# A decoder layer on 8 cores: inverse root by logarithm and exponential on ScalarE, first scores in halves, last strip's transposes in two banks

**Profile.** The page is one execution under the profiler, slowest core; times in us unless marked ns, Lnnn a source line. Parts: engine busy times, 40 slices in busy tenths (PEclk is TensorE's granted clock), DMA queues, the critical chain, the costliest instruction groups (busy, mean ns, idle before and its releaser), DMA issues.

```text
span 95.0 us, 1865 instructions; the slowest of 8 cores (94.0 to 95.0 us)
## 1 busy us (share of the span) xinstructions
PE 81.1 (85%) x598; PEld 57.6 (61%) x598; DVE 63.6 (67%) x212; ACT 59.4 (63%) x218; POOL 33.7 (35%) x90
## 2 busy tenths in 40 slices
PE   4988998989899998999899989986989989769900
PEld 3657876567678775777354766634445659657900
DVE  1266677786686777874688898179599543755591
ACT  2525826846767478465169999639879655677410
POOL 6567134443251455442840002305000062553420
PEclk9999999999999999999999999999999999999995
DMA  0569899960000000000000000000000000000001
GB/s 0 174 174 164 245 332 242 278 226 14 0 0 0 0 0 0 7 0 0 0 0 0 0 7 0 0 7 0 0 7 0 0 0 0 0 0 7 0 0 55
DMA packets 1894, 4.60 MB, mean 48 GB/s; under 512 B 214, under 2 KB 860, under 8 KB 1884
## 3 DMA queue, kind: packets, MB, share of 16 engines
q1 hardware_dynamic: 1728, 4.21, 16.2%
q10 hardware_dynamic: 156, 0.27, 0.7%
HBM read 4.34 MB, written 0.13 MB: 47 GB/s over the span
## 4 chain that ended last, share of the span: by engine, by line
PE 51%; DVE 21%; ACT 12%; POOL 6%; issue 5%; DMA 3%; DVEq 0%; POOLq 0%
PE psum L922 17%; PE psum L919 8%; PE psum L1081 6%; ACT prob L796 5%; PE psum L1087 5%; POOL rstd L355 4%; PE psum L993 4%; ACT ek L691 3%; PE psum L1098 3%; DMA own<-in_own 3%; DVE stats L532 3%; DVE qw L473 3%; DVE mv L536 2%; DVE nkmax L444 2%; DVE joined L579 2%
## 5 line engine op out<-in xcount | busy, mean ns | idle before, releaser
L796 ACT ACTIVATE prob<-psum,negmax 128x128 f32<-128x128 f32 x64 | 17.5, 400 | 2.8 <-DVE negmax L549 2.8
L355 POOL TENSOR_TENSOR rstd<-mv,minus_half 128x1 f32<-128x1 f32 x9 | 5.0, 556 | 29.1 <-DVE mv L536 29.1
L269 POOL TENSOR_TENSOR rstd<-var,minus_half 128x1 f32<-128x1 f32 x12 | 6.6, 550 | 22.1 <-DVE var L424 22.1
L549 DVE TENSOR_REDUCE negmax<-psum 128x4 f32<-128x512 f32 x16 | 10.6, 682 | 2.6 <-PE psum L1081 2.6
L691 ACT ACTIVATE ek<-psum,nkmax 128x128 f32<-128x128 f32 x12 | 4.4, 367 | 11.4 <-DVE nkmax L444 11.4
L1087 PE MATMUL psum<-ident,prob 128*128 128x128 f32 x64 | 9.7, 279 | 0.9 <-ACT prob L796 0.8
L1087 PEld LDWEIGHTS psum<-ident,prob 128*128 128x128 f32 x64 | 7.1, 141 | 2.9 <-ACT prob L796 2.1
L553 DVE COPY probT<-psum 128x512 f32<-128x512 f32 x11 | 7.4, 681 | 1.4 <-PE psum L1087 1.4
L922 PE MATMUL psum<-hT,w_layer 128*128 128x128 f32 x48 | 7.3, 275 | 0.0
L1098 PE MATMUL psum<-probT,v 128*32 128x128 f32 x128 | 6.2, 283 | 0.7 <-DVE probT L553 0.6
L927 PE MATMUL psum<-fill 128*128 128x256 bf16 x24 | 5.5, 411 | 1.4 <-DVE fill L407 1.2
(11 more groups left out here) (135 smaller groups left out, 195.8 us busy)
## 6 DMA issues: line engine op xcount, KB each, us to landing
w<-in_w SPq DMA_DIRECT2D x2, 512.0 KB, 13.9
row<-in_rows SPq DMA_DIRECT2D x1, 896.0 KB, 12.8
w_layer<-in_w_layer SPq DMA_DIRECT2D x1, 768.0 KB, 7.9
w_layer<-in_w_layer SPq DMA_DIRECT2D x2, 256.0 KB, 3.5
w_att<-in_w_att SPq DMA_DIRECT2D x1, 512.0 KB, 9.6
w_layer<-in_w_layer ACTq DMA_DIRECT2D x1, 256.0 KB, 3.5
context<-in_context SPq DMA_DIRECT2D x1, 128.0 KB, 4.9
out<-result SPq DMA_DIRECT2D x2, 64.0 KB, 1.5
```

Source lines behind the costliest of these rows:

```text
L269: pool.tensor_tensor(m.rstd[b][:, :], m.var[b][:, 1:2], m.minus_half[:, :], ALU.pow).then_inc(s.rstd_done[b], 1)
L355: pool.tensor_tensor(m.rstd2[b][:, :], m.mv[b][:, 1:2], m.minus_half[:, :], ALU.pow).then_inc(s.rstd2_done[b], 1)
L549: dve.tensor_reduce(m.negmax[b][:, HS * r:HS * r + HS], strip(b, r), AX.X, ALU.max, negate=True).then_inc(s.max_done[b], 1)
L796: last = act.activation(m.prob[b][:, h, :], m.banks[b][:, r, P * j:P * j + P], ACT.Exp, bias=m.negmax[b][:, h:h + 1])
```

**Timings so far.**

| what | value |
|---|---|
| time, median of 3 | 96.71 us |
| lowest and highest | 96.53 to 97.96 us |
| the profiled execution's own time | 96.75 us |
| span of its slowest core | 95.0 us |
| spans of all cores | 94.0 to 95.0 us |
| PE, PEld busy | 85%, 61% |
| DVE, ACT, POOL busy | 67%, 63%, 35% |
| PE's share of the chain that ended last | 51% |
| DVE's, ACT's and POOL's share of it | 21%, 12%, 6% |

**Computes.**

```
x = ln(x + linear_attention_stack(x))                # 6 layers, x: (16, 128, 128)
# decoder block, 16 heads of 8 columns
a = mha(x, x, causal=True);   y = ln2(a + x)   * g + b        # norm SELF
c = mha(y, context);          z = ln2(c + y)   * g + b        # norm CROSS
h = relu(z @ w1 + b1) @ w2 + b2
w = ln2(h + z) * g + b                                        # norm FFN
x = ln(x + w)                                                 # norm JOIN
t = ln2(x + relu(x @ v1 + c1) @ v2 + c2) * g + b              # norm MOE
x = ln(x + t)                                                 # norm OUT, the result
```

**Patch.**

- The power -0.5 of seven of the twelve norms of the decoder part (batch 0: SELF, FFN; batch 1: CROSS, FFN, JOIN, MOE, OUT) becomes a logarithm and an exponential with factor -0.5 on ACT, with one function table loaded ahead for the whole kernel; the square roots, their table load and the reciprocals go.
- The first batch's copy of the causal attention's keys into heads is made in two halves, and the scores of its first two strips in two halves of heads.
- The last strip of every attention is transposed in two halves, into two banks, each after its own two heads' exponentials, and each is copied by itself.
- The lists of all four compute engines are put in another order; some copies move between DVE and ACT, and on POOL `late(0)` goes ahead of `rebase_joined(1)`.

```diff
...
@@ -207,8 +207,10 @@
 
 
 PROBS_COPIED = (
-    (((True, 1), (False, 1), (True, 2), (True, 3)), ((True, 4), (False, 2), (True, 5), (True, 6))),
-    (((True, 1), (True, 2), (False, 1), (False, 2)), ((True, 3), (True, 4), (True, 5), (False, 3))),
+    ((((False, 1),), ((False, 2),), ((True, 1),), ((True, 3),)),
+     (((True, 4),), ((True, 5),), ((False, 3),), ((True, 7),))),
+    ((((True, 1),), ((True, 2),), ((True, 3),), ((False, 2),)),
+     (((True, 4),), ((True, 5),), ((False, 3),), ((True, 7),))),
 )
 
 
@@ -376,22 +378,18 @@
     first_late(0)
     first_late(1)
     residual_base(1)
-    power2(0, N_SELF)
     rebase(0, SELF)
     power2(1, N_SELF)
     rebase(1, SELF)
     power2(0, N_CROSS)
     rebase(0, CROSS)
-    power2(1, N_CROSS)
     rebase(1, CROSS)
-    power2(0, N_FFN)
     power2(0, N_JOIN)
-    power2(1, N_FFN)
     rebase_joined(0)
+    late(0)
     rebase_joined(1)
     late(1)
     power2(0, N_MOE)
-    late(0)
     power2(0, N_OUT)
 
 def vector_program(dve, m, s):
@@ -477,11 +475,14 @@
         dve.wait_ge(s.rk_ready[b], l + 1)
         dve.tensor_scalar(m.mix[b][:, :], tile(b, 3), m.rk[b][:, :], None, ALU.mult).then_inc(s.mix_ready[b], 1)
 
-    def project_keys(b):
-
+    def project_keys(b, half=None):
+
+        heads = slice(0, HS) if half is None else slice(2 * half, 2 * half + 2)
+        count = heads.stop - heads.start
         dve.wait_ge(s.aK_done, b + 1)
-        dve.scalar_tensor_tensor(m.kT_heads[SELF][b][:, :, :], each(tile(b, 2), HS), m.col[:, C_BK:C_BK + 1],
-                                 spread(m.col[:, C_HEAD:C_HEAD + HS], P), ALU.add, ALU.mult).then_inc(s.kT_ready, 1)
+        dve.scalar_tensor_tensor(m.kT_heads[SELF][b][:, heads, :], each(tile(b, 2), count), m.col[:, C_BK:C_BK + 1],
+                                 spread(m.col[:, C_HEAD + heads.start:C_HEAD + heads.stop], P), ALU.add, ALU.mult)\
+           .then_inc(s.kT_ready, 1)
 
     def project_values(b):
         dve.wait_ge(s.aV_done, b + 1)
@@ -535,11 +536,6 @@
         dve.wait_ge(s.moments[b], 2 * n + 1)
         dve.bn_aggr(m.mv[b][:, :], m.stats[b][:, :]).then_inc(s.moments[b], 1)
 
-    def inverse(n):
-
-        dve.wait_ge(s.std_done, n - N_JOIN + 1)
-        dve.reciprocal(m.rstd2[1][:, :], m.std[:, :]).then_inc(s.rstd2_done[1], 1)
-
     def layer_norm(b, n, src, to):
         dve.wait_ge(s.rstd2_done[b], n + 1)
         dve.tensor_scalar(to[b][:, :], src, m.mv[b][:, 0:1], m.rstd2[b][:, :], ALU.subtract, ALU.mult).then_inc(s.normed[b], 1)
@@ -549,8 +545,15 @@
         dve.tensor_reduce(m.negmax[b][:, HS * r:HS * r + HS], strip(b, r), AX.X, ALU.max, negate=True).then_inc(s.max_done[b], 1)
 
     def probs_out(b, t, r):
-        dve.wait_ge(s.PT_done[b], STRIPS * t + r + 1)
+        dve.wait_ge(s.PT_done[b], (STRIPS + 1) * t + r + 1)
         dve.tensor_copy(m.probT[b][:, HS * r:HS * r + HS, :], strip(b, r)).then_inc(s.probT_ready[b], 1)
+
+    def last_probs_out(b, t, part):
+
+        r = STRIPS - 1
+        dve.wait_ge(s.PT_done[b], (STRIPS + 1) * t + r + part + 1)
+        dve.tensor_copy(m.probT[b][:, HS * r + 2 * part:HS * r + 2 * part + 2, :], pair(b, (1, r)[part], part))\
+           .then_inc(s.probT_ready[b], 1)
 
     def heads_reciprocal(b, t):
 
@@ -592,7 +595,8 @@
     weighted_queries(1, DEPTH - 1)
     moments(1, DEPTH)
     variance(1, DEPTH)
-    project_keys(0)
+    project_keys(0, 0)
+    project_keys(0, 1)
     norm(1, DEPTH)
     project_values(0)
     score_max(0, SELF, 0)
@@ -602,19 +606,20 @@
     project_keys(1)
     project_values(1)
     score_max(0, SELF, 3)
-    probs_out(0, SELF, 0)
     score_max(1, SELF, 0)
+    score_max(1, SELF, 1)
     probs_out(0, SELF, 2)
-    probs_out(0, SELF, 3)
-    score_max(1, SELF, 1)
+    last_probs_out(0, SELF, 0)
+    last_probs_out(0, SELF, 1)
     score_max(1, SELF, 2)
+    score_max(1, SELF, 3)
     heads_reciprocal(0, SELF)
     heads_out(0, SELF)
-    score_max(1, SELF, 3)
     probs_out(1, SELF, 0)
+    probs_out(1, SELF, 1)
     statistics(0, N_SELF, tile(0, 1), s.O_done[0], 1)
     aggregate(0, N_SELF)
-    probs_out(1, SELF, 1)
+    probs_out(1, SELF, 2)
     layer_norm(0, N_SELF, tile(0, 1), m.yn)
     next_features(0, CROSS)
     heads_reciprocal(1, SELF)
...
@@ -660,7 +667,6 @@
     join(1, 0)
     statistics(1, N_JOIN, m.joined[1][:, :], s.normed[1], N_FFN + 1)
     aggregate(1, N_JOIN)
-    inverse(N_JOIN)
     layer_norm(1, N_JOIN, m.joined[1][:, :], m.x2)
     statistics(0, N_MOE, tile(0, 1), s.D_done[0], 2)
     aggregate(0, N_MOE)
@@ -670,13 +676,11 @@
     statistics(1, N_MOE, tile(1, 1), s.D_done[1], 2)
     aggregate(1, N_MOE)
     scale_forward(1, 1)
-    inverse(N_MOE)
     aggregate(0, N_OUT)
     join(1, 1)
     statistics(1, N_OUT, m.joined[1][:, :], s.normed[1], N_MOE + 1)
     aggregate(1, N_OUT)
     layer_norm(0, N_OUT, m.joined[0][:, :], m.result)
-    inverse(N_OUT)
     layer_norm(1, N_OUT, m.joined[1][:, :], m.result)
 
 def scalar_program(act, m, s, a):
...
@@ -737,6 +743,7 @@
             act.activation(m.context_v[b][:, :], tile(b, 2), ACT.Copy).then_inc(s.context_v_ready, 1)
 
 
+    act.preload_act_table_set("natural_log_exp_and_others")
     act.wait_ge(s.half_set, 1)
     act.activation(m.warm[:, :], m.minus_half[:, :], ACT.Exp).then_inc(s.warm_done, 1)
 
@@ -810,15 +817,13 @@
         act.wait_ge(s.OT_done[b], t + 1)
         act.activation(m.oT[b][:, :], tile(b, 0), ACT.Copy).then_inc(s.oT_ready[b], 1)
 
-    def root_table():
-
-        act.wait_ge(s.fill_set, 1)
-        act.activation(m.warm[:, :], m.fill[:, 0:1], ACT.Sqrt).then_inc(s.warm_done, 1)
-
-    def root(n):
-
-        act.wait_ge(s.moments[1], 2 * n + 2)
-        act.activation(m.std[:, :], m.mv[1][:, 1:2], ACT.Sqrt).then_inc(s.std_done, 1)
+    def log_power2(b, n):
+
+        act.wait_ge(s.moments[b], 2 * n + 2)
+        act.activation(m.log_var[b][:, :], m.mv[b][:, 1:2], ACT.Ln).then_inc(s.log_done[b], 1)
+        log_powers[b] += 1
+        act.wait_ge(s.log_done[b], log_powers[b])
+        act.activation(m.rstd2[b][:, :], m.log_var[b][:, :], ACT.Exp, scale=-0.5).then_inc(s.rstd2_done[b], 1)
 
     def relu(b, f, c):
         bias = C_B1 + FC * f + c
@@ -828,35 +833,45 @@
 
     def probs_out(b, t, r):
 
-        act.wait_ge(s.PT_done[b], STRIPS * t + r + 1)
+        act.wait_ge(s.PT_done[b], (STRIPS + 1) * t + r + 1)
         act.activation(m.probT[b][:, HS * r:HS * r + HS, :], m.banks[b][:, r, :].rearrange("p (j n) -> p j n", j=HS), ACT.Copy)\
+           .then_inc(s.probT_last_ready[b], 1)
+
+    def last_probs_out(b, t, part):
+
+        r = STRIPS - 1
+        act.wait_ge(s.PT_done[b], (STRIPS + 1) * t + r + part + 1)
+        act.activation(m.probT[b][:, HS * r + 2 * part:HS * r + 2 * part + 2, :],
+                       m.banks[b][:, (1, r)[part], 2 * P * part:2 * P * part + 2 * P].rearrange("p (j n) -> p j n", j=2), ACT.Copy)\
            .then_inc(s.probT_last_ready[b], 1)
 
     features(0, T_SELF)
     queries(0, SELF)
     softmax(0, SELF, 0, 0)
     softmax(0, SELF, 0, 1)
-    queries(1, SELF)
     softmax(0, SELF, 1, 0)
     softmax(0, SELF, 1, 1)
+    queries(1, SELF)
     softmax(0, SELF, 2, 0)
     softmax(0, SELF, 2, 1)
     softmax(0, SELF, 3, 0)
+    probs_out(0, SELF, 0)
     softmax(0, SELF, 3, 1)
     probs_out(0, SELF, 1)
     softmax(1, SELF, 0, 0)
     softmax(1, SELF, 0, 1)
+    softmax(1, SELF, 1, 0)
     weighted(0, SELF, 0)
     weighted(0, SELF, 1)
-    softmax(1, SELF, 1, 0)
     softmax(1, SELF, 1, 1)
     softmax(1, SELF, 2, 0)
+    softmax(1, SELF, 2, 1)
     heads(0, SELF)
-    softmax(1, SELF, 2, 1)
     softmax(1, SELF, 3, 0)
     softmax(1, SELF, 3, 1)
-    probs_out(1, SELF, 2)
-    probs_out(1, SELF, 3)
+    log_power2(0, N_SELF)
+    last_probs_out(1, SELF, 0)
+    last_probs_out(1, SELF, 1)
     weighted(1, SELF, 0)
     weighted(1, SELF, 1)
     queries(0, CROSS)
@@ -867,40 +882,42 @@
...
-    heads(1, CROSS)
     relu(0, 0, 0)
     relu(0, 0, 1)
+    heads(1, CROSS)
     relu(0, 0, 2)
     relu(0, 0, 3)
+    log_power2(1, N_CROSS)
     features(1, T_FFN, CROSS)
+    log_power2(0, N_FFN)
     relu(1, 0, 0)
     relu(1, 0, 1)
     relu(1, 0, 2)
     relu(1, 0, 3)
-    root_table()
     features(0, T_MOE)
+    log_power2(1, N_FFN)
     relu(0, 1, 0)
     relu(0, 1, 1)
-    root(N_JOIN)
+    log_power2(1, N_JOIN)
     relu(0, 1, 2)
     relu(0, 1, 3)
     features(1, T_MOE)
@@ -908,8 +925,8 @@
     relu(1, 1, 1)
     relu(1, 1, 2)
     relu(1, 1, 3)
-    root(N_MOE)
-    root(N_OUT)
+    log_power2(1, N_MOE)
+    log_power2(1, N_OUT)
 
 def tensor_program(pe, m, s):
     def tile(b, bank):
@@ -1064,10 +1081,19 @@
         if r == 1:
             pe.wait_ge(s.qT_ready[b], SELF + 1)
         if r == 2:
-            pe.wait_ge(s.kT_ready, b + 1)
+            pe.wait_ge(s.kT_ready, b + 2)
         if r == 3:
             pe.wait_ge(s.v_ready, b + 1)
         pe.matmul(m.banks[b][:, r, :], m.ident_bf[:, :], m.mask[:, :, :], start=True, stop=False, skip_group_check=True)
+
```

(111 more changed lines are left out.)

**After the run.** Faster: a run takes 0.52% less time than it did.

| | before | after |
|---|---|---|
| time, median of 20 | 96.75 us | 96.43 us |
| lowest and highest | 96.47 to 98.57 us | 95.52 to 98.68 us |
| ratio after to before, 95% interval | | 0.9948 (0.9926 to 0.9970) |
| profiled execution: span of the slowest core | 95.0 us | 94.9 us |
| profiled execution: the other cores | 94.0 to 94.9 us | 93.1 to 93.8 us |

What follows compares the result with a forecast made beforehand. Attentions from 45 us on were taken as bound by nearly full PE and waits crossing to DVE and ACT, then latency; 0.35 + 0.5 + 0.65 = 1.5 us off 96.71 gave 95.2 us, range 94.0 to 96.9 us.

Steps and rivals of the forecast that it cites:

- the front: Keys' copy and first scores: in halves, the scores start some 0.3 us sooner beside the second copy; 0.35 us saved.
- the attentions: Last strips in two halves: transposes run under exponentials, last copy about 0.4 us; about 0.25 us saved twice, 0.5 us.
- The end: Behind cross attention, where latency counts: norms' new form, freed POOL queue and late sum together, counted as 0.65 us saved.
- the norms: Logarithm and exponential take 0.5 us in all; 0.15 us saved where POOL's power was in the chain, nothing elsewhere.
- the late sum: In front of the second join: its 0.43 us goes off the path.
- a power waited in POOL's queue behind the base sums: The power at 81.63 us waited behind the other batch's base on POOL: up to 0.5 us sooner.
- PE's last feed-forward covers part of the gain: At the end, batch 1's last feed-forward runs on PE meanwhile, so only 0.65 us of the savings is counted.
- The strongest way to the other side: In-order ScalarE held by a logarithm awaiting its variance, three times by about 0.8 us: about 1 us lost, 97.6 us.

**Why the prediction failed.**

The forecast was 95.2 us, 1.5 us less than before. The kernel took 96.43 us, 0.5 us less by the ratio of 0.9948. Two steps of the prediction failed: it put the clock's loss at nothing, and it sized the gain of the front and the attentions at 0.85 us, where 0.37 us came of them.

**The main cause: half of the gain is given back by TensorE's clock.** The time of a launch is that of its slowest core. A core of the changed kernel whose clock does not fall is 1.08 us faster (47.66 us before and 46.58 after, from the start of the copy of batch 0's keys into heads to the end of the last result), and executions in which no core falls take 95.70 us. But in 9 of the 15 executions behind the ratio one or two cores drop to 1.2 GHz and end about 1.3 us later (where a trace shows it, for 3.4 us at the start of cross attention, right behind a stretch in which PE idles for 0.83 and 0.27 us); such an execution takes 96.46 us. With five filler products, whose results nobody reads, in the larger gap, and nothing else, no core fell in 48 core-executions and the kernel took 95.63 us. With only two steps behind the gap put back, batch 0's first copy of transposed probabilities on DVE and its first product with the values on PE, no core fell in 80 and it took 95.85 us. With only the new order of these steps carried over into the kernel before, 11 of 80 fell and it took 97.41 us instead of 96.70 (ratio 1.0042). The prediction had no term for the clock: the page of the profile before showed PE's clock full nearly from end to end, and it took the reordering to be free.

The Trainium skill, "TensorE: Matmul & The Clock Gate", section "Part 1: The HAM clock gate", says of the activity-driven clock gate that "the default state is throttled, and activity releases the throttle", that it knows only the half and the full rate, and that its monitor runs free of the kernel. The runs agree: the clock in the fall is 0.50, the fall follows PE's idle gaps, and it strikes different cores in different executions, while others with the same work (PE busy 1.03 and 1.65 us in the two stretches of 2 us ahead, against 1.07 and 1.62) keep the full clock.

**The front, 0.35 us by halving keys' copy and first scores.** The mechanism was right: the first row maxima start 0.27 us sooner. The gain was not kept: at batch 1's causal norm the changed kernel stands where the old one did (19.75 against 19.83 us from the keys' copy, and 19.86 in a kernel with all of the change but the norms' powers on POOL and their square roots and reciprocals as before). The chain in between lies on ACT, with breaks of 0.2 us in all, from 47.24 to 54.79 us, and ACT had been given the copy of one more strip of batch 0 (and of one fewer of batch 1, later). That this copy took the gain is argued from the chain, not tried alone.

**The attentions, 0.5 us by splitting the last strips.** In that kernel with the norms as before, nothing is gained up to batch 1's causal norm (0.03 us later, front included) and 0.40 us is gained in cross attention: from that norm to the CROSS norm of batch 1 it takes 14.58 us instead of 14.98. So front and attentions, 0.85 us in the forecast, are worth 0.37 us. This is the term that was mis-sized. Why is argued from the chain: two savings of latency were counted where, in the causal attention, the chain stays on ACT's work. The split and the new order of cross attention weren't run apart.

**The end, 0.65 us by the norms and the late sum.** Putting the norms' old form back, and nothing else, costs 0.68 us on undisturbed cores, of which 0.28 lie ahead of batch 1's CROSS norm. That a power waited in POOL's queue behind the base sums was read rightly: with the old form back it waits there again, and the join behind it starts 0.65 us later. The late sum and the orders around it brought next to nothing: with the norms as before, from batch 1's CROSS norm to the end it takes 12.82 us, against 12.85 before. The forecast that PE's last feed-forward covers part of the gain held: in that kernel the chain of waits there runs over PE's feed-forward products for 2.7 us, where the late sum stood in the chain of the kernel before. In all, this part of the kernel takes 12.42 us after, 0.43 less than before.

**The strongest way to the other side** was ScalarE held up by a logarithm. It waited 3.4 us in all for variances (five waits, on one undisturbed core), and yet undisturbed cores ended 0.68 us sooner with the logarithms than without them. So the loss of 1 us did not come.

**What to carry to other kernels.**

When a tuned kernel runs on several cores and the slowest counts, compare the spans and granted clocks of all cores before the profile of the slowest one: seven cores gained 1 us here and the eighth hid it. An order that leaves PE a little emptier around a wait may cost its clock in one execution in two, as here, even when it makes an undisturbed core faster (by 0.22 us here); put a few filler products, whose results nobody reads, into such a gap and measure again. Where the chain stays on one engine for 7 us, count that engine's work before counting on saved latency; here 0.27 us gained ahead of such a stretch was gone behind it.

**What the runs showed of the hardware that was not expected.**

TensorE's clock fell to half on a core whose PE never idled longer than 0.83 us at a time in that stretch and was busy 1.07 and 1.62 of 2 us in the two stretches before. Another core of the same execution, busy 1.03 and 1.65 us there, kept the full clock, so the same order falls in some core-executions and not in others. The kernel before had almost the same gaps, and none of its 208 core-executions had a mean clock as low (four, at 0.982, stay open), so a small difference in order was enough. One core-execution in ten fell (12 of 120), and with eight cores that is more than half of the launches (9 of 15).
